# First attention: the order of four small pieces of TensorE work at the end of each batch element's stage

### What is the reference?

```
q = rms_norm(linear(layernorm(x), q_w, q_b), norm_q_w)
k_img = rms_norm(linear(ctx, k_img_w, k_img_b), norm_k_img_w)
v_img = linear(ctx, v_img_w, v_img_b)
scores = einsum('bqhd,bkhd->bhqk', q, k) / sqrt(32)
out = einsum('bhqk,bkhd->bqhd', softmax(scores), v)
x = x + tanh(g_xattn[0]) * linear(out, o_w, o_b)
```

### What does the change do?

In each stage the second turned keys and the first spreading products (`inverses(i, 0)`) are emitted on TensorE ahead of `weigh(i, 3)`; before, they stood behind it. The work, the ring's order and the other engines' programs stay the same.

```diff
                 if nxt:
                     turn_keys(i + 1, 0)
-                if now:
-                    weigh(i, 3)
-                if nxt:
                     turn_keys(i + 1, 1)
                 if now:
                     inverses(i, 0)
+                    weigh(i, 3)
                 if nxt:
                     turn_queries(i + 1, 0)
                     turn_queries(i + 1, 1)
```

### What does the profiler show before the change?

How to read it: one execution, slowest core, us unless ns; L and a number is a source line. 1 busy time by engine, 2 the same in 40 slices (tenths; PEclk the granted TensorE clock), 3 DMA queues, 4 the chain that set the end, 5 groups by cost and what they waited for, 6 DMA issues and landing times. The chain is left out here.

```text
span 2228.2 us, 43433 instructions
## 1 busy us (share of the span) xinstructions
PE 2151.3 (97%) x18048; PEld 1793.0 (80%) x18048; DVE 1315.5 (59%) x2315; ACT 1082.5 (49%) x1919; POOL 672.5 (30%) x684
## 2 busy tenths in 40 slices
PE   7999999899999999999999999999899998999996
PEld 5766776444589999999999999999777776899996
DVE  7676776689854445444544455454655455767773
ACT  5777533687743344333433343333455544325552
POOL 4111110466422121111111111211354644035663
PEclk9999999999999999999999999999999999999998
DMA  7445202100133223312312223221000000258995
GB/s 294 142 147 171 72 1 115 57 1 1 51 130 122 87 86 114 114 58 76 113 61 111 76 86 112 86 77 39 26 2 2 2 2 30 89 196 260 278 275 104
DMA packets 46931, 215.32 MB, mean 97 GB/s; under 512 B 6160, under 2 KB 6160, under 8 KB 32400
## 3 DMA queue, kind: packets, MB, share of 16 engines
q1 hardware_dynamic: 29968, 139.13, 17.2%
q0 software_dynamic: 16768, 73.41, 11.6%
HBM read 169.00 MB, written 43.52 MB: 95 GB/s over the span
## 5 line engine op out<-in xcount | busy, mean ns | idle before, releaser
L343 POOL TENSOR_TENSOR c_prob<-c_prob,c_inv_mass 128x512 f32<-128x512 f32 x128 | 130.4, 1038 | 353.2 <-DVE c_inv_mass L335 353.2
L325 ACT ACTIVATE c_prob<-abc_banks,c_neg_peak 128x256 f32<-128x256 f32 x256 | 117.7, 472 | 177.7 <-DVE c_neg_peak L317 177.6
L50 PE MATMUL abc_banks<-bc_xt,bc_wq_hi 128*128 128x256 f32 x512 | 147.7, 288 | 0.0
L50 PE MATMUL abc_banks<-c_ctx,c_wk_hi 128*128 128x256 f32 x512 | 146.6, 286 | 0.0
L51 PE MATMUL abc_banks<-bc_xt,bc_wq_hi 128*128 128x256 f32 x512 | 144.9, 283 | 0.0
L52 PE MATMUL abc_banks<-bc_xt,bc_wq_lo 128*128 128x256 f32 x512 | 144.8, 283 | 0.0
L51 PE MATMUL abc_banks<-c_ctx,c_wk_hi 128*128 128x256 f32 x512 | 143.7, 281 | 0.0
L52 PE MATMUL abc_banks<-c_ctx,c_wk_lo 128*128 128x256 f32 x512 | 143.7, 281 | 0.0
L238 PE MATMUL abc_banks<-ab_wq,b_xqt 128*128 128x512 bf16 x512 | 118.7, 383 | 4.3 <-DVE b_h L209 2.2
L2200 DVE TENSOR_TENSOR c_v_lo<-abc_banks,c_v_hi 128x512 fp32r<-128x512 f32 x64 | 44.3, 692 | 133.1 <-ACT c_v_hi L2116 133.1
L1936 POOL DMA_DIRECT2D c_ctx<-kept_scratch x24 | 13.2, 550 | 347.0 <-PE abc_banks L52 347.0
(11 more groups left out here) (594 smaller groups left out, 7211.3 us busy)
## 6 DMA issues: line engine op xcount, KB each, us to landing
bc_xt<-kept_scratch POOLq DMA_DIRECT2D x24, 1024.0 KB, 5.1
c_ctx<-kept_scratch POOLq DMA_DIRECT2D x24, 1024.0 KB, 5.2
e_raw<-e_w SPq DMA_DIRECT2D x15, 1536.0 KB
x_res<-b_w SPq DMA_DIRECT2D x34, 512.0 KB, 5.5
bc_raw<-c_w SPq DMA_DIRECT2D x16, 1024.0 KB, 4.9
h_res<-e_w SPq DMA_DIRECT2D x7, 1536.0 KB
kept_scratch<-bc_xt SPq DMA_DIRECT2D x8, 1024.0 KB, 3.9
kept_scratch<-c_ctx SPq DMA_DIRECT2D x8, 1024.0 KB, 3.9
```

The costliest lines, as they stand in the source:

```text
L50: pe.matmul(out, lhs[0], rhs[1], start=first, stop=False)
L325: ins = act.activation(self.prob[:, u % 2, j, :], self.s_ps[:, j, :], ACT.Exp, bias=self.neg_peak[:, u % 2, j:j + 1], accum_out=self.mass[ ...
L343: pool.tensor_tensor(part, part, self.inv_mass[:, u % 2, js].unsqueeze(2).to_broadcast([P, 2, SEQ]), ALU.mult).then_inc(self.prob_done, 1)
```

### How fast was the old version?

| | before |
|---|---|
| median of 3 executions | 2232.35 us |
| profiled execution, its own time | 2229.9 us |
| its span | 2228.2 us |
| busy: TensorE | 2151.3 us (97%) |
| busy: VectorE | 1315.5 us (59%) |
| busy: ScalarE | 1082.5 us (49%) |
| busy: GpSimd | 672.5 us (30%) |
| 180 to 225 us (one stage): TensorE / VectorE / ScalarE busy | 43.16 / 31.41 / 35.32 us |
| granted TensorE clock from 60 to 400 us | 1.00 |

### Did it help?

The edit hardly moved the run time (-0.39%).

The changed kernel took 2222.05 us, the median of 11 executions (2219.05 to 2227.25); the kernel before took 2229.27 us in the same comparison (11 executions). The ratio is 0.9961 with a 95% interval of 0.9951 to 0.9971: about 8.7 us faster (0.0039 x 2229), with an interval of 6.5 to 10.9 us. The two medians differ by 7.2 us, within that interval. The profiled execution has a span of 2220.3 us against 2228.2 us, 7.9 us shorter.

What follows compares the result with a forecast made beforehand. TensorE was taken to bound the first attention, waiting for exponentials at each stage's end. Gains of 7.7 us (seven stages) and 1 us (last) made 8.7; less 1.5, about 7 us, giving 2225 us, between 2219 and 2231.

Steps and rivals of the forecast that it cites:

- The main cause: End of first-attention stages: turning second keys in TensorE's wait lets the second high copy start at 217.27 instead of 218.54 us.
- The masses 1.1 us earlier in each of seven stages, 7.7 us.: First attention: the second low copy ends at about 218.69, the division starts there instead of at 219.78 us; 7.7 us in all.
- The weighted sums don't start earlier than their exponentials, but they still fit ahead of the turned queries.: TensorE, stage end: sums still wait for exponentials, yet precede the turned queries, which wait for the same low copies.
- 1 us in the last stage: Last stage of the first attention: without keys to turn, the spreading products alone move into the wait, gaining 1 us.
- 1.5 us given back: Of 8.7 us about 1.5 is lost where ScalarE, loaded with feed-forward weights in first stages, or the peaks' chain binds next.
- The total of 7 us: Whole kernel: about 7 us gained, a third of a per cent, after the give-back from 8.7 us.
- The rival: Spreading products wait for the masses' reciprocal, holding up ready sums: 1 us in each of eight stages, 2240 us; no separate chance.

### Why was the prediction right, and where it was off?

The forecast was 2225 us, about 7 us less than the 2232.35 us that the kernel before had taken until then. The comparison gave 2222.05 against 2229.27 us for the kernel before, a ratio of 0.9961 (0.9951 to 0.9971), within the range of 2219 to 2231 us and within 0.5% as forecast.

The way to the 7 us was right in its main step and wrong in a smaller one. A stretch below is the time from the start of the second part of a stage's first masses to the start of its second masses.

- **The main cause.** At the end of each of the first seven stages of the first attention the second masses had to wait for a chain: last exponentials, fourth weighted sums, second keys turned, high copy, low copy, division. The change takes the sums, and the wait for the exponentials, out of that chain. With the second keys alone put ahead of the sums the stretch of stage 5 fell from 10.96 to 10.18 us; with both moved it fell to 10.05 us; with the spreading products alone ahead, which put more work into the wait, only to 10.66 us, and TensorE waited 0.78 us for the second low copy instead. So it is mainly the place of the keys that pays in stages 0 to 6, not the filling of the idle time by itself.
- **The masses 1.1 us earlier in each of seven stages, 7.7 us.** Measured 0.90 to 0.96 us in five stages, 1.26 and 1.44 us in stages 1 and 3, together 7.30 us. Two sizes behind the 1.1 us were off, and they offset each other in part. The chain from the first high copy to the division became 1.27 us shorter in stage 3 and not 1.1: the forecast let each low copy take its 0.69 us before the next operation could start, while the division starts 1.20 us after the first low copy (214.39 to 215.59 us) and not 1.38. And the masses no longer follow the division at once: in stage 5 the division ends at 307.37 us and the masses start at 307.82 us, behind the turned queries. TensorE's own work sets the end now.
- **The two larger ones.** In stages 1 and 3 of the kernel before ScalarE, busy with the rounding of the feed-forward weights, began the last exponentials 0.51 and 0.68 us after the third weighted sums began, in stage 5 only 0.11 us after them. The rows of stage 3 before:

```profile
214.20 1.07 PE L788 MATMUL a_o_ps<-a_prob,a_v 128*32 128x256 f32 x16
...
214.88 1.91 ACT L991 ACTIVATE a_prob<-abc_banks 128x1024 f32<-128x1024 f32 x2
```

With the change the sums of stage 5 start 0.84 us after the last exponentials have ended, and in that room a lateness disappears. In stage 1 the exponentials are as late as before, 0.51 us (121.06 against 120.55 us), and the stretch is 10.06 us, as in all of stages 0 to 6 (10.04 to 10.06 us). In stage 3 of the changed trace the exponentials began only 0.18 us after the third weighted sums, so that stage does not test it. With the second keys alone moved the stretch of stage 1 was 10.54 us: there the place of the spreading products is worth 0.48 us of the 1.26 us.
- **"The weighted sums don't start earlier than their exponentials, but they still fit ahead of the turned queries."** Half right. The sums start as much as 0.8 us after the exponentials are there, and the queries stand behind them. This costs about 0.35 us a stage: were the masses to start 0.10 us after the division, as they did in the kernel before, stage 5 would have gained 1.26 us, and it gained 0.91 us.
- **1 us in the last stage,** where only the spreading products move. Measured 1.16 us, in the whole change and with only the last stage changed.
- **1.5 us given back: this step failed.** The forecast took 1.5 us off the 8.7 us, as ScalarE's load or the chain of the peaks (the row maxima of the scores) would bind next. From the second masses of stage 0 to those of the last stage the kernel is 7.49 us shorter, and the stretches of those stages add up to 7.55 us: nothing came back. The chain of the peaks starts behind the same masses and moves with them, and the waits for the peaks are the same before (first row) and after:

```profile
PEld abc_banks L756 <- DVE a_neg_peak L1185: 6.4, 8, 1.7
PEld abc_banks L756 <- DVE a_neg_peak L1183: 6.4, 8, 1.7
```

The load of ScalarE had the opposite sign, it made stages 1 and 3 gain more.
- **The total of 7 us.** By the stretches the eight stages gain 8.46 us, about 1.3 us more than the 7.2 us that the forecast's terms come to. The ratio gives 8.7 us (6.5 to 10.9), which holds both. That the two medians differ by 7.2 us, as forecast, is luck.
- **The rival**, that spreading products held up by the reciprocals would make 2240 us: it did not come about. In the changed kernel's timeline of stage 3 the reciprocal ends at 212.20 us (210.45 + 1.75), 1.5 us before the spreading products start, and these follow the keys at once. With the spreading products alone ahead, and VectorE late through a load, they did wait 0.87 us for a reciprocal in stage 3 (215.42 us), but the exponentials were later still and the sums began at 216.97 us with them.

"Perfetto Trace Analysis" of the Trainium skill, section Optimization Strategy, says to look for the gaps of the most contended engine, find what blocks it there, and make that dependency start sooner. The traces agree. Here the gap that shows and the dependency to move are not at the same instruction: TensorE's largest wait for another engine was before the sums (7.3 us in eight stages), and the instruction whose start had to move was the turning behind them.

### What carries over to other kernels?

When an engine waits in program order for one producer, look at what stands behind the waiting instruction and starts a chain through other engines: move the head of that chain ahead of the wait, rather than just any work. Follow the chain to the next thing that waits, and size the gain as the smaller of the chain's shortening and the room until the engine's own work is back to back. Compare a repeated stretch of the trace by stage; here it separates 0.1 us where the medians leave several microseconds open.

### What did the runs show of the hardware?

Where TensorE goes from one form of matmul to another (128*128, 128*32 and so on in the rows), its weight loads stand idle even with nothing to wait for. Ahead of each turning that follows weighted sums (128*128 behind 128*32) they sit idle 0.41 us, 14 times in the kernel after (5.8 us), and ahead of the sums that follow the spreading products 0.33 us, 7 times (2.3 us). Between the turned keys and the spreading products, both 128*128, the trace shows no idle. In the kernel before, the switch ahead of the sums was hidden under the wait for the exponentials, and it came into the open when the wait was filled. "TensorEngine Tiling (Array Packing)" of the Trainium skill, section Key Properties, has a change of tiling mode drain the engine; these rows agree.

The idle of the weight loads is more than the matmuls lose, since by the trace the matmul before still runs in it (383.92 + 1.07 = 384.99 us, behind the start of the next). The last stage of the kernel after:

```profile
383.92 1.07 PE L788 MATMUL a_o_ps<-a_prob,a_v 128*32 128x256 f32 x16
384.92 1.13 PE L811 MATMUL a_ring<-a_inv_mass,picks_spread 128*128 128x256 f32 x4
386.03 1.07 PE L788 MATMUL a_o_ps<-a_prob,a_v 128*32 128x256 f32 x16
386.92 1.91 PE L798 MATMUL a_ring<-a_prob,picks_share 128*32 128x256 f32 x32
```

From the start of sixteen weighted sums to the next matmul it is 1.00 us when that one has another form (383.92 to 384.92) and 0.89 us when it has the same (386.03 to 386.92). So here the switch costs the matmuls about 0.11 us, where its weight loads sit idle 0.41 us. No run leaves the switches out, so their share in the 10.05 us is not measured.
